# Layers 0 and 1 of a four-layer image block: products, Relu and norm of successive chunks in another order, with more PSUM banks

**Trace summary.** The page is one execution under the profiler, slowest core; times in us unless marked ns, Lnnn a source line. Parts: engine busy times, 40 slices in busy tenths (PEclk is TensorE's granted clock), DMA queues, the critical chain, the costliest instruction groups (busy, mean ns, idle before and its releaser), DMA issues. The chain is left out here.

```text
span 40394.6 us, 270531 instructions
## 1 busy us (share of the span) xinstructions
PE 29251.1 (72%) x61476; PEld 11541.5 (29%) x61476; DVE 33936.9 (84%) x33869; ACT 19958.1 (49%) x37509; POOL 30996.0 (77%) x14776
## 2 busy tenths in 40 slices
PE   6777777777777777777777777777777777777777
PEld 3232232322323223232232322323223232232322
DVE  7969879698796987969879698796987969879698
ACT  4545545455454554545545455454554545545455
POOL 6949869498694986949869498694986949769497
PEclk8888888888888888888888888888888888888888
DMA  3424324243242432424324243242432424324243
GB/s 104 151 83 152 135 100 151 85 151 134 100 152 84 152 134 101 152 84 152 134 102 151 83 152 134 101 152 84 151 133 103 151 84 151 133 102 152 84 152 132
DMA packets 1387317, 5029.10 MB, mean 124 GB/s; under 512 B 164272, under 2 KB 165816, under 8 KB 1381440
## 3 DMA queue, kind: packets, MB, share of 16 engines
q1 hardware_dynamic: 1385536, 5010.20, 35.5%
HBM read 4938.25 MB, written 71.30 MB: 124 GB/s over the span
## 5 line engine op out<-in xcount | busy, mean ns | idle before, releaser
L662 PE MATMUL PS<-WORK,CST 128*128 128x512 f32 x36096 | 19792.8, 693 | 8395.9 <-POOL WORK L556 7606.2
L545 POOL TENSOR_TENSOR WORK<-WORK,XN 128x1024 f32<-128x1024 f32 x8192 | 19253.1, 2383 | 1.3
L662 PEld LDWEIGHTS PS<-WORK,CST 128*128 128x128 f32 x36096 | 7532.0, 220 | 20965.6 <-POOL WORK L556 10427.4
L1026 ACT ACTIVATE PS<-WORK,AN 128x512 f32<-128x512 f32 x17408 | 11307.0, 679 | 1984.9 <-DVE WORK L1576 1092.8
L1568 DVE TENSOR_TENSOR_SCAN PS<-PS,HST,WORK 128x512 f32<-128x512 f32 x8960 | 10975.2, 1272 | 45.4 <-ACT PS L1026 32.1
L1568 DVE TENSOR_TENSOR_SCAN WORK<-PS,HST,WORK 128x512 f32<-128x512 f32 x5376 | 6582.9, 1267 | 0.0
L556 POOL TENSOR_TENSOR WORK<-WORK,CWIDE 128x1024 f32<-128x1024 f32 x2048 | 4864.0, 2375 | 118.3 <-issue 65.2
L1026 ACT ACTIVATE HST<-PS 128x2 f32<-128x2 f32 x5152 | 858.6, 167 | 6586.2 <-DVE WORK L1576 6152.6
L632 POOL MEMSET XN<- 128x66 f32 x32 | 4.9, 154 | 5101.7 <-DVE SM L1414 5003.0
L1576 DVE TENSOR_TENSOR WORK<-PS,WORK 128x1024 f32<-128x1024 f32 x3072 | 3763.0, 1225 | 105.2
L1026 ACT ACTIVATE WORK<-PS 40x512 f32<-40x512 f32 (+2 forms) x1600 | 935.5, 598 | 3547.7 <-PE PS L662 2867.3
(11 more groups left out here) (158 smaller groups left out, 25260.5 us busy)
## 6 DMA issues: line engine op xcount, KB each, us to landing
XN<-xbc_rows SPq DMA_DIRECT2D x4096, 512.0 KB, 3.6
WORK<-xbc_rows SPq DMA_DIRECT2D x2816, 512.0 KB, 4.3
CWIDE<-xbc_rows SPq DMA_DIRECT2D x2304, 512.0 KB, 4.2
BIG<-in_spec_dram SPq DMA_DIRECT2D x32, 2048.0 KB, 12.3
X<-in_x_dram SPq DMA_DIRECT2D x68, 512.0 KB, 4.8
xbc_rows<-WORK SPq DMA_DIRECT2D x512, 64.0 KB, 3.1
out_dram<-X SPq DMA_DIRECT2D x64, 512.0 KB, 5.1
xbc_rows<-WORK SPq DMA_DIRECT2D x128, 32.0 KB, 1.6
```

The source lines that it names most:

```text
L545: nc.gpsimd.tensor_tensor(S.both(S.Q[u % 6]), S.both(S.DU[u // SN % 2]), S.wide(S.BW, u).unsqueeze(1).to_broadcast([P, 2, NT]), MUL).then_ ...
L662: return nc.tensor.matmul(o, w, r, start=start, stop=stop)
L1026: return nc.scalar.activation(o, i, f, **k)
```

**Timings so far.**

| quantity | value |
|---|---|
| time, median of 3 runs | 40388.22 us (40377.25 to 40404.15) |
| profiled execution, its own time | 40396.46 us |
| its span in the trace | 40394.6 us |
| mean granted TensorE clock | 0.875 of full speed |
| TensorE matmul busy | 29251.1 us (72%) |
| VectorE busy | 33936.9 us (84%) |
| ScalarE busy | 19958.1 us (49%) |
| GpSimd busy | 30996.0 us (77%) |

**Task.**

```python
# layer 0: linear attention
qkv = einsum('bhwc,cf->bhwf', gn(x), w_qkv); q, k, v = split(qkv, 3)    # 4 heads of 32
q = softmax(q, axis=-2) * scale          # over the 32 entries of a head
k = softmax(k, axis=-1)                  # over the 4096 pixels
context = einsum('bhdn,bhen->bhde', k, v)
out = einsum('bhde,bhdn->bhen', context, q)
out = einsum('bhwc,cd->bhwd', out, w_out) + b_out
x = x + layernorm(out) * g_ln + b_ln     # over the 128 channels
# layer 1: Fourier mixing along both axes, then a feed-forward
h  = forward_fourier(gn(x), w1, w2)
h1 = relu(einsum('bmni,ih->bmnh', h, ff_w0) + ff_b0)                    # 128 -> 512
h2 = einsum('bmnh,ho->bmno', h1, ff_w1) + ff_b1                         # 512 -> 128
x  = x + layernorm(h2) * ln_g + ln_b
# layers 2 and 3: convolutions and state-space scans over the pixels
```

**Change tried.** Layer 0: the keys' exponential, one instruction over 4096 columns, becomes eight over 512 columns, each with its own sum, issued among the copies of the values; the eight sums are added by VectorE. The copies of the transposed keys move from VectorE to ScalarE, where the four exponentials of the queries are issued among them. TensorE waits for one piece of the keys' exponential ahead of each chunk's transposes. The output product uses four banks (0, 1, 4, 5); TensorE issues it two chunks ahead of the variance, and ScalarE squares one chunk ahead. Layer 1: TensorE's order becomes hidden product of j+1, variance of j-1, product of j; ScalarE takes Relu of j+1, reciprocal root of j-1, square of j; VectorE takes Relu of j+1 and then the norm of j-1. The arithmetic is otherwise the same.

```diff
+        OUT0 = [bank(i) for i in (0, 1, 4, 5)]
...
@@ TensorE
-            def tail(layer, project):
-                ...
-                for j in range(NCH):
-                    if base + j >= 2:
-                        e.wait_ge(t_norm, base + j - 1)
-                    project(j).then_inc(t_proj, 1)
-                    if j:
-                        variance(j - 1)
-                variance(NCH - 1)
+            def variance(c):
+
+                e.wait_ge(t_sq, c + 1)
+                if c >= 2:
+                    e.wait_ge(t_rstd, c - 1)
+                mm(bank(2 + c % 2), cst["ones"], SQ[c % 2]).then_inc(t_var, 1)
...
-                e.wait_ge(k_exp, 1)
                 e.wait_ge(v_copied, 2 * NCH)
...
                 for g in range(NCH):
+                    e.wait_ge(k_exp, g + 1)
                     if g >= 2:
                         e.wait_ge(kT_copied, g - 1)
...
                 e.wait_ge(m2_ready, 1)
-                e.wait_ge(qT_copied, NCH)
-                tail(0, lambda j: mm(bank(j % 2), M2S, QC[:, ch(j)]))
+
+                def project(j):
+
+                    e.wait_ge(qT_copied, min(j + 3, NCH))
+                    if j >= 4:
+                        e.wait_ge(t_norm, j - 3)
+                    mm(OUT0[j % 4], M2S, QC[:, ch(j)]).then_inc(t_proj, 1)
+
+                project(0)
+                project(1)
+                for j in range(NCH):
+                    if j + 2 < NCH:
+                        project(j + 2)
+                    if j == 0:
+                        e.wait_ge(qT_copied, NCH)
+                    variance(j)
...
                 def project(j):
-                    if j == 0:
-                        hidden(0)
-                    if j + 1 < NCH:
-                        hidden(j + 1)
+                    e.wait_ge(t_norm, NCH + max(j - 1, 0))
                     e.wait_ge(h_reluA, 2 * j + 2)
                     e.wait_ge(h_reluV, 2 * j + 2)
                     for f in range(4):
                         r = mm(bank(j % 2), FW1[:, ch(f, P)], H1[j % 2][:, ch(f)], f == 0, f == 3)
-                    return r
-                tail(1, project)
+                    r.then_inc(t_proj, 1)
+
+                hidden(0)
+                for j in range(NCH):
+                    if j + 1 < NCH:
+                        hidden(j + 1)
+                    if j:
+                        variance(NCH + j - 1)
+                    project(j)
+                variance(2 * NCH - 1)
@@ ScalarE
                     act(w3(VT[:, ch(g, 256)], a=2), w3(bank(2 + g % 4), a=2)[:, :, P:2 * P], ACT.Copy).then_inc(v_copied, 1)
-                e.wait_ge(k_shift, 1)
-                e.wait_ge(k_copied, NCH)
-                act(KC, KC, ACT.Exp, bias=KMX[:, 9:10], accum_out=KMX[:, 10:11]).then_inc(k_exp, 1)
-                for i in range(4):
-                    e.wait_ge(q_shifted, 4 * i + 4)
-                    act(QT[:, ch(i, 1024)], QT[:, ch(i, 1024)], ACT.Exp).then_inc(q_exp, 1)
+                    if g % 2:
+                        j = g // 2
+                        e.wait_ge(k_shift, 1)
+                        e.wait_ge(k_copied, j + 1)
+                        act(KC[:, ch(j)], KC[:, ch(j)], ACT.Exp, bias=KMX[:, 9:10],
+                            accum_out=KMX[:, j:j + 1]).then_inc(k_exp, 1)
+                for g in range(NCH):
+                    if g % 2 == 0:
+                        i = g // 2
+                        e.wait_ge(q_shifted, 4 * i + 4)
+                        act(QT[:, ch(i, 1024)], QT[:, ch(i, 1024)], ACT.Exp).then_inc(q_exp, 1)
+                    e.wait_ge(kT_made, g + 1)
+                    act(KT[:, ch(g)], bank(g % 2), ACT.Copy).then_inc(kT_copied, 1)
...
-                tail(0, vec["b_out_c"])
+
+                def square(j):
+                    e.wait_ge(t_proj, j + 1)
+                    if j >= 2:
+                        e.wait_ge(t_var, j - 1)
+                    act(SQ[j % 2], OUT0[j % 4], ACT.Square, bias=vec["b_out_c"]).then_inc(t_sq, 1)
+
+                square(0)
+                for j in range(NCH):
+                    if j + 1 < NCH:
+                        square(j + 1)
+                    rstd(j)
...
                 relu(0)
                 for j in range(NCH):
                     if j + 1 < NCH:
                         relu(j + 1)
+                    if j:
+                        rstd(base + j - 1)
                     square(j)
-                    if j:
-                        rstd(j - 1)
-                rstd(NCH - 1)
+                rstd(2 * NCH - 1)
@@ VectorE
-                for g in range(NCH):
-                    e.wait_ge(kT_made, g + 1)
-                    V.tensor_copy(KT[:, ch(g)], bank(g % 2)).then_inc(kT_copied, 1)
+                e.wait_ge(k_exp, NCH)
+                link(V.reduce_sum(KMX[:, 10:11], KMX[:, 0:8], AXX))
+                link(V.reciprocal(KMX[:, 11:12], KMX[:, 10:11]))
                 e.wait_ge(ctx_made, 1)
...
                 relu(0)
-                for j in range(NCH):
+                for j in range(NCH + 1):
                     if j + 1 < NCH:
                         relu(j + 1)
-                    e.wait_ge(t_rstd, NCH + j + 1)
-                    t = RS[j % 2]
-                    V.scalar_tensor_tensor(t, bank(j % 2), vec["ffb1_c"], t, ADD, MUL).then_inc(t_norm, 1)
-                    e.wait_ge(t_norm, NCH + j + 1)
-                    link(V.tensor_scalar(t, t, vec["g1"], vec["b1"], MUL, ADD))
-                    V.tensor_tensor(X[:, ch(j)], X[:, ch(j)], t, ADD).then_inc(x_added, 1)
                     if j:
-                        stats(2, j - 1)
+                        norm(1, j - 1, bank((j - 1) % 2), vec["ffb1_c"], vec["g1"], vec["b1"])
```

More of the change, by code:

```diff
@@ L669, in group_norm @@
                 e.wait_ge(xn_ready, 2 * layer + 1)
-            def tail(layer, project):
-                base = NCH * min(layer, 2)
-                def variance(j):
-                    e.wait_ge(t_sq, base + j + 1)
-                    if base + j >= 2:
-                        e.wait_ge(t_rstd, base + j - 1)
-                    mm(bank(2 + j % 2), cst["ones"], SQ[j % 2]).then_inc(t_var, 1)
-                for j in range(NCH):
-                    if base + j >= 2:
-                        e.wait_ge(t_norm, base + j - 1)
-                    project(j).then_inc(t_proj, 1)
-                    if j:
-                        variance(j - 1)
-                variance(NCH - 1)
+            def variance(c):
[3 more added lines that the diff above has]
+                mm(bank(2 + c % 2), cst["ones"], SQ[c % 2]).then_inc(t_var, 1)
             def block0():
@@ L1037, in group_norm, with rstd @@
                 act(SM[:, 7:8], SM[:, 6:7], ACT.Exp, scale=-0.5).then_inc(gn_rstd, 1)
[L1039 to L1050, removed]
-                for j in range(NCH):
[L1052 to L1055, removed]
-                    if j:
-                        rstd(j - 1)
-                rstd(NCH - 1)
+            def rstd(c):
+                e.wait_ge(t_var, c + 1)
+                if c:
+                    e.wait_ge(t_rstd, c)
+                link(act(LV, bank(2 + c % 2), ACT.Ln, bias=vec["eps"]))
+                if c >= 2:
+                    e.wait_ge(x_added, c - 1)
+                act(RS[c % 2], LV, ACT.Exp, scale=-0.5).then_inc(t_rstd, 1)
             def block0():
@@ L1115, in square @@
                     act(SQ[j % 2], bank(j % 2), ACT.Square, bias=vec["ffb1_c"]).then_inc(t_sq, 1)
[L1117 to L1124, removed]
                 relu(0)
@@ L1430, in normalise, with norm @@
                     V.tensor_scalar(o, i, SM[:, 7:8], SM[:, 8:9], MUL, SUB).then_inc(signal, 1)
-            def tail(layer, bias, g, b):
-                for j in range(NCH):
-                    e.wait_ge(t_rstd, NCH * layer + j + 1)
-                    t = RS[j % 2]
-                    V.scalar_tensor_tensor(t, bank(j % 2), bias, t, ADD, MUL).then_inc(t_norm, 1)
-                    e.wait_ge(t_norm, NCH * layer + j + 1)
-                    link(V.tensor_scalar(t, t, g, b, MUL, ADD))
-                    V.tensor_tensor(X[:, ch(j)], X[:, ch(j)], t, ADD).then_inc(x_added, 1)
-                    if j:
-                        stats(layer + 1, j - 1)
+            def norm(layer, j, out, bias, g, b):
+                e.wait_ge(t_rstd, NCH * layer + j + 1)
+                t = RS[j % 2]
+                V.scalar_tensor_tensor(t, out, bias, t, ADD, MUL).then_inc(t_norm, 1)
+                e.wait_ge(t_norm, NCH * layer + j + 1)
+                link(V.tensor_scalar(t, t, g, b, MUL, ADD))
+                V.tensor_tensor(X[:, ch(j)], X[:, ch(j)], t, ADD).then_inc(x_added, 1)
+                if j:
+                    stats(layer + 1, j - 1)
             def block0():
@@ L1464, in block0 @@
                     V.tensor_tensor(q, q, s.unsqueeze(2).to_broadcast([P, 32, DH]), MUL).then_inc(q_norm, 1)
-                for g in range(NCH):
-                    e.wait_ge(kT_made, g + 1)
```

(9 more changed lines are left out.)

**Predicted.** No engine was taken to bound the kernel where the change acts; dependent engines wait for each other. 16.5 - 1 + 15 + 26 = 56.5 us an image, 904 us in all, gives 39,485 us, range 39,380 to 39,660.

**Outcome.** The edit saved 2.4% of the run time.

The changed kernel takes 39437.26 us (median of 4 runs, 39424.39 to 39448.27), the kernel before 40388.22 us (median of 3, 40377.25 to 40404.15): 951 us less, 59.4 us for each of the sixteen images. The ratio is 0.9763, with a 95% interval of 0.975 to 0.9777. A fourth run of the kernel before was disturbed (41463.38 us) and is left out of these numbers.

What follows compares the result with a forecast made beforehand.

Steps and rivals of the forecast that it cites:

- Keys: Layer 0, last value copy to `M2S`: 35.1 us becomes 18.5 with transposes and context beside the queries' normalisation, 16.5 us saved an image.
- Pieces of the keys' exponential among the value copies: Layer 0, value copies: the exponential's pieces issued among them cost back about 1 us an image.
- Layer 0's output: Layer 0's output and norm: with four banks VectorE sets the pace, 27.5 us against 42.6, 15 us saved an image.
- Feed-forward: Layer 1's feed-forward stretch: 7.7 us a chunk, hidden product and variance no longer waiting; 73 us against 99, 26 saved an image.
- The rest of the image: Stretches outside keys, layer 0's output and feed-forward: the forecast sum gives them no saving, apart from the pieces' cost.
- The rival: Scans: TensorE's clock falls after denser work; 70 us more an image would give 40,600 us; chance of slower 0.015.

**Why the prediction was right, and where a term was off.**

The forecast was 39,485 us in a range of 39,380 to 39,660, with 56.5 us saved an image. Measured were 39437.26 us and 59.4 us an image. The kernel is faster by 2.4% (ratio 0.9763, interval 0.975 to 0.9777). The mechanism was the forecast one, engines that waited for each other in layers 0 and 1; two terms were mis-sized (a cost of 1 us that did not come, a gain that was set 2.7 us too low), and the keys' gain came out right by a sum whose terms did not.

**The main cause.** Instructions of one engine run in their program order, and in the old order work that another engine was waiting for stood behind work that was not yet ready or could have come later. Of the 59.7 us saved an image (by the traces), 43.2 came from the last stretches of layers 0 and 1 (17.73 and 25.48) and 16.46 from the keys. For the keys it was VectorE: its copies of the transposed keys, for which TensorE waited, stood behind 11 us of normalising queries. In the last stretches of both layers (the feed-forward is that of layer 1) it was TensorE: the product of chunk j waited for VectorE's norm of chunk j-2, in the feed-forward the next hidden product ahead of it did too, and the variance of chunk j-1, whose operand was ready, stood behind. So the norm of j-2 was followed by the product of j, then the variance and reciprocal root of j-1, and only then the norm of j-1: every chunk waited for the one before. The kernel before shows it in its timeline of layer 0's output:

```profile
2630.82 0.69 ACT L1026 ACTIVATE WORK<-PS,VEC 128x512 f32<-128x512 f32 x1 [0.17 <-PE PS L662]
...
2634.05 1.12 PE L662 MATMUL PS<-WORK,L0S 128*128 128x512 f32 x2 [2.23 <-DVE WORK L1437]
...
2635.02 1.02 PE L662 MATMUL PS<-WORK,CST 128*128 128x512 f32 x2
...
2638.26 1.13 PE L662 MATMUL PS<-WORK,L0S 128*128 128x512 f32 x2 [2.23 <-DVE WORK L1437]
...
2643.32 2.07 PE L662 MATMUL PS<-WORK,L0S 128*128 128x512 f32 x2 [2.23 <-DVE WORK L1437]
...
2649.33 2.08 PE L662 MATMUL PS<-WORK,L0S 128*128 128x512 f32 x2 [2.23 <-DVE WORK L1437]
```

The square of the second chunk is ready at 2631.51. Its variance starts at 2635.02, right behind the product, which left TensorE idle for 2.23 us. The Trainium skill, page "PSUM — Partial Sum Buffer", section "Engine vs sequencer instructions", says that matmuls start and complete in program order; this trace agrees, as the ready variance did not pass the waiting product.

TensorE's clock was lower too where it kept waiting. The chunk from 2634.05 took 4.21 us at a granted clock of 1.00; the one from 2643.32, with the same wait of 2.23 us, took 6.01 us at 0.50. The five chunks from 2634.05 to 2660.33 took 26.28 us where five of 4.21 would take 21.05. So an estimate from these lines gives the lower clock 5.2 of the 16.8 us that this image saved in its output (42.56 to 25.76), and the waits themselves the rest: a chunk of 4.21 us at full clock is still far from the 2.57 us that VectorE needs.

What broke this loop was tested from both sides. In layer 0's output the stretch took 43.5 us before and 25.8 after; with two banks, the variance put ahead of the product on TensorE and the reciprocal root ahead of the next square on ScalarE it took 29.8 us, and with four banks and the old order of all engines 25.2 us. In the feed-forward, 94.4 us before and 68.9 after, the variance put ahead of the product gave 68.9 us with the wait left in its old place, and the wait moved behind the hidden product gave 73.0 us with the variance in its old place. So one move that takes the waiting product out of the way of the variance is enough: in the output the banks alone gave all of the gain and the order alone 13.7 of 17.7 us, in the feed-forward the variance alone gave all and the wait alone 21.4 of 25.5 us. Left open is how much of the feed-forward's gain also needs the new order on ScalarE and VectorE, which both of its runs kept; before, TensorE also waited 0.58 us in some chunks for VectorE's Relu, which stood behind a norm, and after the change it does not.

**Keys, forecast 16.5 us saved: 16.46 measured.** The forecast was that transposes and context would run beside the queries' normalisation at full clock. They do: the granted clock in this stretch is 1.00 (0.71 before). But that the number fits so well is luck. The forecast took TensorE's 19.02 us times 0.71 as 13.5 us of work at full clock and added 5 for start and end; measured are 15.63 us busy at 1.00 and 2.46 us idle, so one term was 2.1 too small and the other 2.5 too large. The 0.71 is a mean that includes 10.8 us in which TensorE stood idle at a clock of 0.50, so it says less about the matmuls than it seems to. What held the stretch was VectorE's queue first: with the copies back on VectorE, and the exponential still in pieces, the stretch took 31.2 us; with the exponential whole and the copies on ScalarE 22.7 us.

**Pieces of the keys' exponential among the value copies, forecast 1 us lost: this term was mis-sized.** The stretch with them took 29.06 us against 29.19, and 29.07 with the exponential put back whole; they cost nothing that can be measured. ScalarE had waited some 0.4 us ahead of each value copy, and a piece holds it for 0.71 us every second copy (from 2512.27 to 2512.98), so the pieces mostly fit into the idle time although eight of them occupy ScalarE longer (8 x 0.71 = 5.7 us) than the whole exponential with its sum (3.7 us).

**Layer 0's output, forecast 15 us saved: 17.73 measured; mis-sized too.** The forecast set 27.5 us, for VectorE's pace, 5 us to fill and some low clock, against one image's 42.6. The mean of the old stretch was 43.49 us, 0.9 more than in that image. VectorE's pace and the 5 us were right: the first norm starts 5.12 us after the first product, and from the second on they follow each other at 2.57 us with hardly a gap. The 1.9 us allowed for a low clock were not needed: at 0.88 TensorE is busy for 15.22 of 25.76 us only, and VectorE does not wait for it.

**Feed-forward, forecast 26 us saved: 25.48 measured.** The terms hold: eighteen matmuls a chunk take 7.72 us, and 7.1 us of end chain are left beside eight chunks. The forecast named the freed hidden product and the freed variance side by side, as if both were needed; the runs show that the variance alone brings all of it and the wait alone 21.4 us.

**The rest of the image, forecast as unchanged, took 1.0 us less.** The rival, that denser work would lower TensorE's clock in the scans, is not borne out: their granted clock was 0.88 in both traces and layer 2's scans took 1972.54 us against 1972.18.

**What to carry to other kernels.**

Where two engines hand work back and forth over chunks, write down for each engine what stands in front of the instruction that ends another engine's wait. An instruction that waits for the result of a chain must not stand ahead of an earlier link of that chain; either reorder it, or give it buffers enough that it does not wait, and expect one of the two to give most or all of the gain (here the banks alone 18.3 us and the order alone 13.7 where the whole change gave 17.7, and in the feed-forward the variance alone 25.5 and the wait alone 21.4 where it gave 25.5). The same holds for a short copy behind a long block of another task: here copies of 0.69 us behind 11.1 us of normalisation cost 13.1 us an image, and the 3.7 us exponential, which is seen more easily, cost 4.6.

**What the runs showed of the hardware.**

TensorE's clock adds a scatter of its own to stretches that a change does not touch. The Fourier part, with the same 421 matmuls, took 71.2 us in most images after the change and up to 79.6 in others. The busy time by stretch of the changed kernel, first a slice of an image in which the part took 71.2 us, then three slices of one in which it took 79.5; columns as above:

```profile
5038.00:5048.00 10.00, 9.84 (x70) 9.70 (x70) 6.23 (x12) 1.15 (x3) 0.00 (x0) 0.76 0.01 2
7496.00:7506.00 10.00, 10.00 (x51) 10.00 (x51) 4.32 (x9) 0.77 (x2) 0.00 (x0) 0.50 0.01 2
7506.00:7516.00 10.00, 10.00 (x49) 9.67 (x49) 4.24 (x8) 0.77 (x2) 0.00 (x0) 0.50 0.00 0
7516.00:7526.00 10.00, 9.96 (x69) 9.78 (x68) 6.51 (x12) 1.58 (x3) 0.00 (x0) 0.76 0.00 0
```

The first image's part began at 5028.84, and the clock rose in the slice from 5038. The other's began at 7486.78, stayed at 0.50 (1.2 GHz) through the slices from 7496 and 7506, with TensorE busy all the time, and rose only in the slice from 7516. That cost 8.3 us. Over 79 us it took in two of sixteen images of the changed kernel, in one of the kernel before, and in ten of the changed kernel with the keys' exponential put back whole.

What decides between the two, and why layer 2's scans took between 1971.4 and 1976.8 us an image with unchanged instructions, no run here shows. So the totals of kernels that differ by one stretch differ by more or less than that stretch: with the keys' exponential put back whole by 155 us where the stretch gave 73, with the output's two banks and new order by 124 where it gave 64.
